# Six groups of the first dense layer's residual and norm move into the recurrence's last turn

**Profile.** One profiled execution on the slowest core, in us unless ns is written; L12 is line 12 of the kernel. 1 busy time (PEld: TensorE's weight loads), 2 busy tenths in 40 slices (PEclk: granted clock), 3 DMA queues, 4 the chain that ended last, 5 costly groups with the idle time before them and its releaser, 6 DMA issues. The chain is left out here.

```text
span 829.3 us, 12485 instructions
## 1 busy us (share of the span) xinstructions
PE 756.1 (91%) x4589; PEld 640.9 (77%) x4589; DVE 538.0 (65%) x1371; ACT 455.5 (55%) x795; POOL 210.4 (25%) x342
## 2 busy tenths in 40 slices
PE   6999999999999994988686898999799999999995
PEld 6899878899988883654225676889699999999994
DVE  3899767777776766998575688698323434343434
ACT  2666676667675753555565776255554444444441
POOL 3354321211110105673004576043200101010101
PEclk9999999999999997899895999999799999999998
DMA  5212070000000000000000000000000000000001
GB/s 169 77 57 69 24 209 1 1 0 2 1 1 0 1 1 0 1 1 1 0 0 2 1 1 2 1 2 1 1 1 9 19 21 18 20 19 20 20 19 46
DMA packets 16781, 17.41 MB, mean 21 GB/s; under 512 B 1616, under 2 KB 11472, under 8 KB 16720
## 3 DMA queue, kind: packets, MB, share of 16 engines
q1 hardware_dynamic: 16720, 16.61, 6.9%
HBM read 12.41 MB, written 4.19 MB: 20 GB/s over the span
## 5 line engine op out<-in xcount | busy, mean ns | idle before, releaser
L691 ACT ACTIVATE gates<-ps,lbias 128x512 f32<-128x512 f32 (+1 forms) x252 | 148.2, 637 | 16.8 <-PE ps L112 13.1
L363 POOL TENSOR_TENSOR H<-hf,H 128x512 fp32r<-128x512 f32 (+1 forms) x36 | 50.2, 1395 | 209.0 <-DVE H L513 208.9
L110 PE MATMUL ps<-H,lstm 128*128 128x512 f32 (+1 forms) x252 | 94.2, 374 | 0.5 <-ACT gates L691 0.5
L1466 ACT ACTIVATE f_h<-ps 128x512 f32<-128x512 f32 x96 | 57.5, 599 | 65.8 <-PE ps L112 62.9
L112 PE MATMUL ps<-H,lstm 128*128 128x512 f32 (+1 forms) x252 | 92.8, 368 | 0.0
L111 PE MATMUL ps<-H,lstm 128*128 128x512 f32 (+1 forms) x252 | 92.7, 368 | 0.0
L131 DVE TENSOR_TENSOR f_a<-ps,f_a 128x512 fp32r<-128x512 f32 x32 | 22.1, 691 | 86.8 <-ACT f_a L124 86.8
L682 ACT ACTIVATE tanc<-cell 128x512 f32<-128x512 f32 (+1 forms) x72 | 41.9, 582 | 66.4 <-DVE cell L570 55.7
L507 DVE TENSOR_TENSOR hf<-gates,tanc 128x512 f32<-128x512 f32 (+1 forms) x72 | 46.8, 650 | 41.3 <-ACT tanc L682 31.3
L1429 PE MATMUL ps<-whole,f_h 128*128 128x128 f32 x512 | 59.9, 275 | 0.7 <-ACT f_h L1466 0.7
L1429 PEld LDWEIGHTS ps<-whole,f_h 128*128 128x128 f32 x512 | 58.5, 192 | 1.1 <-ACT f_h L1466 1.1
(11 more groups left out here) (223 smaller groups left out, 1852.4 us busy)
## 6 DMA issues: line engine op xcount, KB each, us to landing
fc<-in_xt SPq DMA_DIRECT2D x16, 256.0 KB, 2.7
out<-f_res SPq DMA_DIRECT2D x32, 128.0 KB, 1.9
lraw<-in_lstm_w SPq DMA_DIRECT2D x8, 256.0 KB, 3.0
late_raw<-in_late_w SPq DMA_DIRECT2D x8, 96.0 KB, 3.0
whole<-in_whole_w SPq DMA_DIRECT2D x1, 576.0 KB, 3.7
gnn<-in_gnn_w SPq DMA_DIRECT2D x1, 192.0 KB, 2.5
row_i<-in_src SPq DMA_DIRECT2D x1, 128.0 KB, 3.1
bg0b<-in_bg SPq DMA_DIRECT2D x1, 64.0 KB, 3.2
```

The source lines that it names most:

```text
L110: nc.tensor.matmul(out, wh, xh, start=start, stop=False)
L363: nc.gpsimd.tensor_tensor(lo_, cols(c, hf[:, c.q, 0:c.n]), f32(hi_), ALU.subtract).then_inc(H_done, 1)
L691: nc.scalar.activation(gates[:, c.q, g, 0:c.n], ps[:, 4 * c.q + g, 0:c.n], ACT.Tanh if g == 2 else ACT.Sigmoid, bias=m.lbias[:, col:col + ...
L1466: nc.scalar.activation(BUF[s][:, k, :], ps[:, BANK[s][k], :], ACT.Relu).then_inc(hi[s], 1)
```

**Starting point.**

| What | us |
|---|---|
| Median of 3 runs (833.39 to 834.11) | 833.52 |
| The profiled execution's own time | 831.02 |
| Its span | 829.3 |
| PE busy in it | 756.1 (91%) |
| DVE busy | 538.0 (65%) |
| ACT busy | 455.5 (55%) |
| POOL busy | 210.4 (25%) |

**Task.**

```python
# layer 0: graph convolution, then an LSTM over windows of p steps, p = 1..4
h = relu(adj @ (x @ Wg0 + bg0)); h = relu(adj @ (h @ Wg1 + bg1))
for p in 1..4:
    wins = h[:, :nw * p].reshape(B * nw, p, H)
    h[:, idx] = last LSTM state of each window        # float32
x = layernorm(x + h)
# layer 1
agg = A_hat @ x
h = relu(batchnorm(agg @ W1.T + b1)); out = batchnorm(h @ W2.T + b2)
x = layernorm(x + out)
# layers 2 (edge attention) and 3 (three graph products) follow
```

**Modification.** Tiles move so that `pre1` is allocated before the recurrence, over whose space `lstm`, `gates` and others now lie. `l1_first` becomes a set of pieces with its semaphores in the recurrence's block. Add, row statistics (`bn_stats`, now `bn_aggr`), and root (GpSimd's power in place of ScalarE's square root and a reciprocal) of groups 0 to 5 run in the last turn (p = 4, i = 1); the norm of groups 0 to 10 is ScalarE's, of the others VectorE's. The remaining slots follow in the same block. VectorE waits for x ahead of the cells of p = 2. Smaller edits stand in `l1_second` (matmul per half of `relu`, statistics one group behind, a first square root at i = 2) and in the stages behind it.

```diff
+            at1 = -(-nc.sbuf_base // 32) * 32
             m.pre1 = pre1.enter_context(nc.sbuf_tensor("pre1", [128, 2, B, T], F32))
-            l1_first(nc, m)
+            front(nc, m, at0, at1, x, xt, adj, gnn_w, lstm_w, whole_w, late_w, vecs, bg0, bg1, src, dst)
...
                 for c in later_cells:
+                    if (c.p, c.i, c.s, c.q) == (*END, SKIPS - 1, 0):
+                        for g in range(2, 7):
+                            l1.total(pool, g)
+                            l1.roots(pool, g - 2)
...
+                ADD_LATE, ADD_END = {(0, 1): 0, (1, 0): 1, (1, 1): 2, (2, 0): 3, (3, 0): 5}, {(2, 0): 4}
+                COUNT = {(0, 1): 0, (1, 0): 1, (1, 1): 2, (2, 0): 3, (2, 1): 4, (3, 0): 5}
+                SHIFT = {(1, 0): 0, (1, 1): 1, (2, 0): 2, (2, 1): 3, (3, 0): 4, (3, 1): 5}
                 summed, last = 0, None
+                v.wait_ge(x_landed, 16 * 5)
                 for c in later_cells:
...
                         state(last)
+                        if here in ADD_LATE:
+                            l1.add(v, ADD_LATE[here])
...
+                    if here in COUNT:
+                        l1.count(v, COUNT[here])
+                    if here in ADD_END:
+                        l1.add(v, ADD_END[here])
+                    if here in SHIFT:
+                        l1.shift(v, SHIFT[here])
                     last = c
                 state(last)
+                for k in range(l1.SLOTS):
+                    l1.vector(v, k)
+                l1.coefs(v)
...
+                for s in range(2, SKIPS):
+                    l1.turn(pe, 2 * s - 2, e[s, 0].bank_free[0])
+                    from_x(e[s, 0], after=2 * s - 2)
+                    from_h(e[s - 1, 1])
+                    from_h(e[s, 0])
+                    l1.turn(pe, 2 * s - 1, e[s, 1].bank_free[0])
+                    from_x(e[s, 1], after=2 * s - 1)
+                from_h(e[SKIPS - 1, 1])
+                pe.wait_ge(x_landed, 16 * 5)
+                for k in range(l1.SLOTS):
+                    l1.tensor(pe, k)
...
+                NORM = {(1, 1): 0, (2, 0): 1, (2, 1): 2, (3, 0): 3}
...
+                    if (c.p, c.i) == END and (c.s, c.q) in NORM:
+                        l1.norm_a(act, NORM[c.s, c.q])
                     last = c
+                l1.copy(act, 0)
                 tanh_cell(last)
+                l1.norm_a(act, 4)
+                for k in range(1, l1.SLOTS):
+                    l1.scalar(act, k)
...
+    def norm_a(act, g):
+        act.wait_ge(shifted, g + 1)
+        for b, x in enumerate(group4(X[:, g, :])):
+            n = g * GB + b
+            last = nc.scalar.activation(x, x, ACT.Identity, bias=below[:, n:n + 1], scale=mv[:, n, 1:2])
+        last.then_inc(normed_a, 1)
...
+    def add(v, g):
+        v.wait_ge(turned, g + 1)
+        nc.vector.tensor_tensor(X[:, g, :], ps[:, TURN_BANK[g], :], X[:, g, :], ALU.add).then_inc(added, 1)
+
+    def count(v, g):
+        v.wait_ge(added, g + 1)
+        for b in range(g * GB, (g + 1) * GB):
+            last = nc.vector.bn_stats(stats[:, b, :], m.X[:, b, :])
+        last.then_inc(counted, 1)
+        gather_rows(nc, v, mv, stats, g, counted, gathered)
```

More of the change, by code:

```diff
@@ L261, in sem, with early @@
             return ctx.enter_context(nc.semaphore(name))
[L263 to L268, removed]
-            return t
[L271 to L275, removed]
+        place = [at0, at1]
+        def early(name, shape, dt=F32, over=0):
+            t = nc.alloc_sbuf_tensor_at(name, shape, dt, offset=place[over])
+            place[over] += -(-4 * math.prod(shape[1:]) // 32) * 32
+            return t
+        m.lstm = early("lstm", [128, 2, LSTM_COLS], F32R, over=1)
+        gates = early("gates", [128, 2, 4, 512], over=1)
+        ig = early("ig", [128, 2, 512], over=1)
+        fc = early("fc", [128, 2, 512], over=1)
+        cell = early("cell", [128, 2, 512], over=1)
+        tanc = early("tanc", [128, 2, 512], over=1)
+        assert place[1] <= at1 + 4 * 2 * B * T
         hf = sb("hf", [128, 2, 512])
+        at2 = -(-nc.sbuf_base // 32) * 32
         hs = sb("hs", [128, 2, 2, 512], F32R)
@@ L401, in _ @@
                         cut_state(order[i - 4])
+                l1.begin(pool)
                 for c in later_cells:
+                    if (c.p, c.i, c.s, c.q) == (*END, SKIPS - 1, 0):
+                        for g in range(2, 7):
+                            l1.total(pool, g)
+                            l1.roots(pool, g - 2)
+                    if (c.p, c.i, c.s, c.q) == (*END, SKIPS - 1, 1):
+                        for g in (7, 8):
+                            l1.total(pool, g)
+                        l1.roots(pool, 5)
                     if c.end:
                         cut_state(c)
+                    if (c.p, c.i, c.s, c.q) == (*BEFORE_END, SKIPS - 1, 0):
+                        for g in range(2):
+                            l1.total(pool, g)
+                for g in range(6, NG):
+                    l1.roots(pool, g)
+                    if g + 3 < NG:
+                        l1.total(pool, g + 3)
+                l1.root_of(pool)
             @block.vector
@@ L570, in _, with from_x @@
                         vec.tensor_tensor(c_, ig[:, q, 0:c.n], fc[:, q, 0:c.n], ALU.add).then_inc(cell_done, 1)
+                    if here in COUNT:
[4 more added lines that the diff above has]
+                        l1.shift(v, SHIFT[here])
                     last = c
                 state(last)
+                for k in range(l1.SLOTS):
+                    l1.vector(v, k)
+                l1.coefs(v)
             @block.tensor
             def _(pe):
-                def from_x(c):
+                def from_x(c, after=None, gate=0):
                     if c.p == 1:
@@ L580, in from_x @@
                     xh, xl = in_H(c)
-                    for j, g in enumerate(c.gates):
-                        wait(pe, gate_act, c.bank_free[j])
+                    for g in c.gates if after is None else [g for g in c.gates if g != gate] + [gate]:
+                        wait(pe, gate_act, c.bank_free[c.gates.index(g)])
+                        if g == gate and after is not None:
+                            pe.wait_ge(l1.added, after + 1)
                         out_ = cols(c, ps[:, 4 * c.q + g, 0:c.n])
@@ L662, in _ @@
                     for i in range(cells.turns(p)):
+                        if (p, i) == END:
+                            continue
                         from_x(by[p, i, 0, 0])
@@ L675, in _ @@
                         held = by[p, i, p - 1, 1]
+                e = {(s, q): by[(*END, s, q)] for s in range(SKIPS) for q in range(2)}
+                from_x(e[0, 0])
                 from_h(held)
+                from_x(e[1, 0])
+                l1.turn(pe, 0, held.gate0 + 3)
+                from_x(e[0, 1])
+                l1.turn(pe, 1, held.gate0 + 3)
+                from_h(e[1, 0])
+                from_x(e[1, 1], after=1, gate=1)
+                for s in range(2, SKIPS):
[9 more added lines that the diff above has]
+                    l1.tensor(pe, k)
             @block.scalar
@@ L770, in add_and_count @@
     last.then_inc(counted, 1)
[L773 to L786, removed]
 def late(m, name, k, a=0, b=None):
@@ L810, in l1_first @@
[L810 to L877, removed]
-                            nc.vector.bn_stats(st1[:, t, i - 5, :], pre1[:, t, i - 5, :]).then_inc(judged, 1)
-                slots(DEPTH, slot)
-                v.wait_ge(judged, 2 * NG)
-                chain = Chain(v, chs)
-                for t in range(2):
-                    batch_coef(nc, v, t + 1, chain, st1[:, t, :, :].rearrange("p g s -> p (g s)"),
-                               m.vec[:, V_G1 + t:V_G1 + t + 1], m.vec[:, V_BE1 + t:V_BE1 + t + 1],
-                               m.bn1[:, 0, t:t + 1], m.bn1[:, 1, t:t + 1], tmp[:, t, :], rec, root)
-            @block.scalar
-            def _(act):
-                nc.scalar.activation(m.loga[:, :], m.loga[:, :], ACT.Ln, bias=m.eps_log[:, 0:1]).then_inc(logged, 1)
-                act.wait_ge(made, 1)
-                def slot(i, parity):
-                    u = (parity + 1) % 2
-                    if live(i, 4):
-                        wait(act, wide, 2 * (i - 5))
-                        act.wait_ge(agged, i - 3)
-                        nc.scalar.activation(agg[:, parity, :], ps[:, 0, :], ACT.Copy).then_inc(copied, 1)
-                    if live(i, 5):
-                        for t in range(2):
-                            act.wait_ge(wide, 2 * (i - 5) + t + 1)
-                            nc.scalar.activation(pre1[:, t, i - 5, :], ps[:, 2 * u + 2 + t, :], ACT.Identity,
-                                                 bias=m.vec[:, V_B1 + t:V_B1 + t + 1]).then_inc(kept, 1)
-                    if live(i, 2):
-                        act.wait_ge(halves[3], i - 1)
-                        nc.scalar.activation(ln[:, parity, 3, :], ln[:, parity, 2, :], ACT.Sqrt, bias=eps[:, 0:1],
```

(255 more changed lines are left out.)

19 lines of the change are left out of this document (6 added, 13 removed).

**Outcome.** The edit saved 0.52% of the run time.

| What | Before | After |
|---|---|---|
| Median of 6 runs, us | 833.05 (830.73 to 834.11) | 827.85 (826.64 to 831.30) |
| The profiled execution's own time, us | 831.02 | 826.64 |
| Its span, us | 829.3 | 824.9 |

The ratio of the times is 0.9948, with a 95% interval from 0.9925 to 0.9971: faster by about 5 us, where 5 us slower was forecast. The page after shows the 40 slices of 20.6 us.

The account below looks back on a forecast made before the run. It took TensorE to bound the recurrence and VectorE the first dense stage. From 833.5 us, plus 12 for the wait for x, minus 7 for the moved dense work, it forecast 838 us, range 830 to 845.

Parts of the forecast that it names:

- the gain of the moved work: First dense stage and last turn: 17 us less in the stage, about 10 us longer turn, net gain 7 us.
- the edits behind it: Stages behind the first dense stage: their reordering was said to come to nothing.
- The wait for x stops the recurrence: Recurrence, before the first p = 2 cell: VectorE stands about 10.5 us, TensorE 10.3 us; cost 12 us with low clock.
- the low clock behind the pause: Recurrence, after TensorE's stop: about 4 us at granted clock 0.50 before it rises, 2 us more.
- The last turn gets longer: Recurrence's last turn: 16 us of VectorE work, 6.6 us of transposes and products waiting for an add; about 10 us longer.
- What is left of the dense stage: First dense stage, six groups done earlier: VectorE keeps 55 us, about 61 with latency and coefficients, down from 78.3 us.
- the early square root: Loading the square-root table early, behind the first dense stage: said to come to nothing.

**Why the prediction was wrong.**

The time fell from 833.05 to 827.85 us (ratio 0.9948, 0.9925 to 0.9971), where 838 was forecast. **The main cause of the measured gain is two small edits in the stages behind the dense layer, which the forecast put at nothing.** With those two edits alone in the kernel before, it took 827.16 us against 832.56 beside it. With everything but those two, the changed kernel took 832.65 us against 832.85. The move that the change is about, and the early wait that came with it, cancelled each other. The first edit is the order of two pieces of ScalarE's work at the entry of the last layer, the second puts GpSimd's last product of the third layer's softmax one slot earlier.

Two terms of the forecast's sum failed, by about 6 us each: the gain of the moved work, 7 us where 13.4 were measured, and the edits behind it, nothing where 5.7 were. With either alone put right the forecast would have been near 832 us; it took both to reach 828.

- **The wait for x stops the recurrence: right, a little small.** VectorE was said to stand for 10.5 us ahead of its first cell of p = 2, TensorE for 10.3 us, and the low clock behind the pause to cost 2 us more, 12 in all. VectorE waited 11.5 us for the DMA, TensorE stood for 10.7, and its matmuls then started 0.43 instead of 0.23 us apart for 4.4 us, which is 2.1 us. Its first product with the state came 11.4 us late, and from the low clock on the cells ran 13.6 us late, with a TensorE too full to win it back. With the wait moved to the first add of x, in the last turn, the kernel took 813.75 us instead of 827.85: the wait costs 14.1 us, two more than forecast. The Trainium skill's page "TensorE: Matmul & The Clock Gate", section "What's actually happening", describes the low clock as the state of an idle array that activity releases; the granted clock of 0.50 (1.2 GHz) from 120 to 128 us and its rise at 129.8 agree.
- **The last turn gets longer: right, mis-sized.** Forecast were 10 us; it grew by 14.7. TensorE waited 6.1 us before matmuls whose bank still held a group's transposes until VectorE's add, 3.7 us before transposes for the same reason, and 1.0 us for a sum. At the end the last state stood behind group 5's shift, which waited 2.5 us for GpSimd's power. The clock fell too: from 314 to 318 us it was 0.57 in the mean and TensorE did 12 matmuls, where 18 is its pace at full clock (45 in 10 us), so about 1.3 us more by this estimate. The forecast had no such term.
- **What is left of the dense stage: this term failed by 11 us.** The forecast put 61 us where 49.8 were measured (78.3 before). It priced a row of small instructions as mean time times count: 4 x 0.28 us for a group's statistics, 4 x 0.34 for a norm, 4 x 0.15 for the aggregates. The busy time that the profile of the kernel before gives beside that mean was lower, 14.0 us for 64 statistics or 0.22 each, because one begins before the last has ended. The timeline has four statistics in 0.87 us and four aggregates in 0.38. Ten groups' add, statistics and aggregates so took 19.2 us, not 24, and norms and shifts 6.9, not 9. The column statistics took 20.7 us, not 22, and latency and coefficients 3, not 6; these two are not explained by the overlap. So last turn and dense stage together gave 13.8 us in the trace, and 13.4 in the run with the late wait and without the two edits behind (819.48 against 832.85 us). Forecast were 7.
- **Overlap was not the larger part of that gain.** With nothing of the dense layer in the last turn, but its cheaper slots, ScalarE's norm and the missing barrier kept, the kernel took 818.1 us; with six groups in the turn 813.75. So the guests are worth about 4 us, and the rest of the 13.4, about 9 us, is cheaper work behind, some 1 us of it in the second dense stage. How the 9 us split among norm, aggregate and barrier was not tried, and with four runs of each kernel that spread over 4.7 and 5.9 us the split itself is rough.
- **"The reordered stages behind it come to nothing": this term failed by 5 to 6 us, and it turned a draw into a gain.** The forecast gave it no price. ScalarE used to norm a later group first and convert the first product of the last layer after it, and TensorE stood 4.1 us for it; in the other order it stands 2.2 us. Behind the 4.1 us the granted clock fell to 0.50 in all three traces that have the old order, for 3 to 10 us; behind the 2.2 us it stayed at 1.00 in four traces and fell for 7 us in a fifth. This edit alone took the kernel before to 830.05 us (ratio 0.9962, 0.9949 to 0.9975). The softmax product one slot earlier cut another wait of TensorE, from 2.1 to 0.5 us, and took it on to 827.16. How much of either edit is wait and how much clock can't be split by these runs. The forecast's doubt about the early square root was right as far as it can be seen: the second dense stage got 1.1 us shorter with all its edits, which were not separated.

The measured 14.1, 13.4 and 5.7 us come from one chain of kernels, each with one thing more, so that they add up to the changed kernel's time is no check. The check is in the others: the two edits gave 5.4 us alone in the kernel before and 4.8 us in the changed kernel with its early wait (832.65 to 827.85 us), and the wait and the move together gave 0.2 us. The forecast's 12, 7 and 0 differed from the chain's terms by 2, 6 and 6 us.

**What to carry to other kernels.**

When work moves into an earlier stage, put each new wait at its first use: a wait for a load, written ahead of the loop, cost 14.1 us, nearly three times what the whole change gained. Take the price of a row of short instructions from its busy time over its count, not from the mean time of one. And read the trace at every place the diff touches, above all where TensorE has just idled: an order of two operations on ScalarE, at the entry of the last layer, was worth 2.8 us. Where a gain hangs on the clock, look at more than one trace of the stage: behind the same wait of 2.1 or 2.2 us the clock fell in one kernel and not in another.

**What the hardware showed that was not expected.**

Some of VectorE's operations on two tiles in SBUF become much longer beside a GpSimd operation that reads SBUF. In the last turn of the changed kernel, the forget product took 1.77 us and the sum behind it 1.63, where 0.69 is usual. VectorE's timeline, then GpSimd's, of the same microseconds:

```profile
343.74 1.77 DVE L597 TENSOR_TENSOR fc<-gates,cell 128x512 f32<-128x512 f32 x1
345.55 1.63 DVE L600 TENSOR_TENSOR cell<-ig,fc 128x512 f32<-128x512 f32 x1
```

```profile
343.31 1.66 POOL L368 TENSOR_TENSOR H<-hf,H 128x512 fp32r<-128x512 f32 x1 [6.16 <-DVE H L535]
344.93 3.40 POOL L1031 TENSOR_TENSOR c_hsum<-H 128x512 f32<-128x512 f32 x2
```

The first of the two is not the guests' doing. GpSimd makes the low part of H in the kernel before too, and there the same product took as long:

```profile
316.22 1.72 DVE L567 TENSOR_TENSOR fc<-gates,cell 128x512 f32<-128x512 f32 x1
```

The second runs beside the guests' sum of H, which the kernel before does not have at this place; there the sum took 0.69 us. The Trainium skill's page "SBUF — State Buffer", section "Who interferes with whom", says that a VectorE instruction with two inputs in SBUF contends with a GpSimd instruction that reads SBUF. The trace agrees, with 2.0 us in this pair, 0.9 of it from the guests; GpSimd's making of the low part ran 1.66 us where 1.27 was usual. So guests on GpSimd are not free for VectorE, even where GpSimd itself stands idle.
